# V for the next chunk is made earlier in a half, and the scale and bias of two norms move from VectorE to ScalarE

### What does this kernel compute?

```python
# x: (32, 256, 64, 2) -> token stage, for 256 steps of l and 256 channels h
V = jnp.exp(log_dA[:, :, None] * jnp.arange(L))
h = 2.0 * jnp.einsum('chn,hnl->chl', C_term, V).real        # 32 x 256 x 256

# attention-like stage (RWKV), with k, v, r and a channel mix
kvr = _layernorm(h, g1, b1) @ W_tm                           # norm 1: g1, b1
y, _ = _wkv(time_decay, time_first, k, v)                    # recurrence over time
x = h + r * y
xn = _layernorm(x, g2, b2)                                   # norm 2: g2, b2
kk = (xn @ W_cm) * cmk4 + xp4 * (1.0 - cmk4)
rr = jax.nn.sigmoid(xn * cmr + xp * (1.0 - cmr))
x = x + rr * (jnp.square(jax.nn.relu(kk)) @ W_cp)
h = _layernorm(h + x)                                        # norm 3

# feed-forward stage: five products, 256 -> 1024 -> 1024 -> 1024 -> 256
f = silu(h @ w1 * s1) * (h @ w2 * s2)
f = gelu(gelu(f @ h1 * sh1) @ h2 * sh2) @ w3 * s3
out = _layernorm(h + f)                                      # norm 4
```

### What was edited?

`V` for the next chunk is made in the early part of a half and no longer in the middle (t = 0) and at the end (t = 1): in j = 1 part 0 before the first centering and part 1 after `d_center`; in j = 0 one instruction behind each of the gates 3 to 7, and the last sum behind `b_r`. Its scratch is `e1[:, 1]` and not `Vt` from chunk 3 on, so `d_sq`, which writes `Vt`, waits for no `V` of the chunks after 2. The DMA that brings the table and the input for a chunk is issued in the half before. Scale and bias of norms 1 and 2 (two VectorE instructions each) become two ScalarE instructions each; the update of `rr` on VectorE (`b_r`) then stands further back. The variance matmul of `d` goes from behind `w5` to behind `w7` (j = 0) and from the other variances to behind `h(1,0)` (j = 1), and `b_rstd3` goes ahead of `d_rstd`.

```diff
 # DMA queue, stages(u, j)
-                if a is not None and more(a):
-                    load_a(a + 1)
...
+                if a is not None and a + 2 < CH:
+                    load_a(a + 2)
 # ScalarE
+            def a_gain(n, p):
+                after(eng, a_vec, "xn", n)
+                for h in range(CT):
+                    eng.activation(xn[:, h], xn[:, h], ACT.Identity, bias=col("b1", h),
+                                   scale=col("g1", h)).then_inc(*a_act.step(f"xg{h}"))
+
+            def b_gain(n, p):
+                after(eng, b_vec, "xn", n)
+                for h in range(CT):
+                    eng.activation(xn2[:, h], xn2[:, h], ACT.Identity, bias=col("b2", h),
+                                   scale=col("g2", h)).then_inc(*b_act.step(f"xg{h}"))
...
-                after(eng, g_vec, "vs1", min(beside(n), CH - 1))
+                after(eng, g_vec, "vs1", 2)
                 eng.activation(sq4, hres[:, slot(n)], ACT.Square).then_inc(*d_act.step("sq"))
...
+                if prev is not None:
+                    b_rstd3(prev, prev % 2)
                 if d is not None:
                     d_rstd(d, dp)
-                if prev is not None:
-                    b_rstd3(prev, prev % 2)
                 if j == 0 and a is not None:
                     a_prev(a, ap)
+                    a_gain(a, ap)
                 if C:
                     tables(GELU)
+                if j == 1 and b is not None:
+                    b_gain(b, bp)
                 if j == 0:
-                    gelu(1, 0, 1)
+                    gelu(1, 0)
+                    if b is not None:
+                        b_gain(b, bp)
+                    gelu(1, 1)
                 else:
                     gelu(2, 0, 1)
                     if a is not None:
                         a_prev(a, ap)
+                        a_gain(a, ap)
                     gelu(2, 2)
 # VectorE, a_norm and b_norm (the same for g2, b2 and xn2)
-                after(eng, a_vec, "xn", n)
-                for h in range(CT):
-                    eng.tensor_scalar(xn[:, h], xn[:, h], col("g1", h), col("b1", h), ALU.mult,
-                                      ALU.add).then_inc(*a_vec.step(f"xg{h}"))
 # VectorE, stages(u, j)
+                def v(*parts):
+                    if A and more(a):
+                        for part in parts:
+                            g_v(a + 1, int(part[1]), part[0])
...
+                if j == 1:
+                    v("a0", "c0", "s0")
                 if B:
                     b_center(b, bp)
...
-                gates(2, 3, 4, 5, 6, 7)
+                gates(2, 3)
+                if j == 0:
+                    v("a0")
+                gates(4)
+                if j == 0:
+                    v("c0")
+                gates(5)
+                if j == 0:
+                    v("s0")
+                gates(6)
+                if j == 0:
+                    v("a1")
+                gates(7)
+                if j == 0:
+                    v("c1")
+                else:
+                    v("a1", "c1", "s1")
                 if A and j == 0:
                     a_norm(a, ap)
                 if B:
                     b_norm(b, bp)
                 if D:
                     d_out(d, dp)
+                if B and j == 0:
+                    b_r(b, bp)
+                if j == 0:
+                    v("s1")
                 if A and j == 1:
                     a_norm(a, ap)
                 if prev is not None:
                     b_newton3(prev, prev % 2)
+                if B and j == 1:
+                    b_r(b, bp)
...
                 if A:
                     wkv_bb(a, ap)
-                    if more(a):
-                        g_v(a + 1, 0)
                 relu(3)
...
-                if A and more(a):
-                    g_v(a + 1, 1)
 # TensorE
-                    after(eng, a_vec, "xg1", n)
+                    after(eng, a_act, "xg1", n)
...
-                    if D:
-                        d_var(d, dp)
...
-                    w(4, 5)
+                    w(4, 5, 6, 7)
                     if D:
                         d_var(d, dp)
-                    w(6, 7)
...
                     h(1, 0)
+                    if D:
+                        d_var(d, dp)
                     h(0, 1)
```

More of the change, by code:

```diff
@@ L339, in build @@
         a_act = Line(sem("a_act"), ["x_slot", "x", "sq", "lnv", "rstd", "kp0", "kp1", "vp0", "vp1", "rp0", "rp1",
+                                    "xg0", "xg1",
                                     "thr", "d1", "d2", "lns", "ef1", "ef2", "thy0", "thy1"])
-        a_vec = Line(sem("a_vec"), ["xc", "nt", "nv", "ny", "xn", "xg0", "xg1", "v0", "v1", "r0", "r1", "k0", "k1",
+        a_vec = Line(sem("a_vec"), ["xc", "nt", "nv", "ny", "xn", "v0", "v1", "r0", "r1", "k0", "k1",
                                     "mc", "m", "d10", "d11", "sc", "s", "bb", "dl0", "dl1",
@@ L347, in build @@
                                   "mean3", "var3"])
-        b_act = Line(sem("b_act"), ["sq", "kp0", "kp1", "rp0", "rp1", "lnv", "rstd", "rr", "sq3"])
+        b_act = Line(sem("b_act"), ["sq", "kp0", "kp1", "rp0", "rp1", "lnv", "rstd", "xg0", "xg1", "rr", "sq3"])
         h_act = Line(sem("h_act"), ["lnv3", "rstd3"])
-        b_vec = Line(sem("b_vec"), ["xc", "nt", "nv", "ny", "xn", "xg0", "xg1", "r0", "r1"]
+        b_vec = Line(sem("b_vec"), ["xc", "nt", "nv", "ny", "xn", "r0", "r1"]
                      + [s for i in range(4) for s in (f"k{2*i}", f"k{2*i+1}", f"q{i}")]
@@ L641, in _ @@
             put_pass(4)
+            load_a(3)
             for r in range(RING):
@@ L1197, in opening @@
                 a_prev(0, 0)
+                a_gain(0, 0)
                 piece(16)
@@ L1219, in opening @@
                 a_rstd(1, 1)
+                b_gain(0, 0)
                 a_prev(1, 1)
+                a_gain(1, 1)
                 any_low(NPIECE - 1)
@@ L1430, in o_state, with g_v @@
                 onto(eng.tensor_copy(x1w[:, 1, :, NT], x1_first[:]), o_vec, "x1")
[L1432 to L1448, removed]
+            def g_v(n, t, *parts):
+                flat_vt = Vt[:].rearrange("p c l -> p (c l)") if n <= 2 else flat(e1[:, 1])[:, 0:QC * P]
+                vt = flat_vt.rearrange("p (q l) -> p q l", l=P)
+                for part in parts or "acs":
+                    if part == "a":
+                        if t == 0:
+                            eng.wait_ge(ld_a, 128 * (n + 1))
+                            after(eng, a_pe, "tok1", n - 1)
+                        elif n == 0:
+                            after(eng, o_pe, "tok", 0)
+                        eng.tensor_tensor(outer(V[:, t]), powers_of(t, 0), steps_of(t, 42),
+                                          ALU.mult).then_inc(*g_vec.step(f"va{t}"))
+                    elif part == "c":
+                        after(eng, g_vec, f"va{t}", n)
+                        if n > 2:
+                            after(eng, x_vec, "x1s", n - 2)
+                        eng.tensor_tensor(outer(vt), powers_of(t, 16), steps_of(t, 32), ALU.mult).then_inc(*g_vec.step(f"vc{t}"))
+                    else:
+                        after(eng, g_vec, f"vc{t}", n)
+                        eng.tensor_tensor(V[:, t], V[:, t], vt, ALU.add).then_inc(*g_vec.step(f"vs{t}"))
@@ L1450, in newton, with flat @@
+            def flat(w):
+                return w.rearrange("p l t -> p (l t)")
             def newton(line, n, y, t, tag="", stat=S_ST):
@@ L1483, in a_mix @@
                                              ALU.mult, ALU.add).then_inc(*a_vec.step(f"{name}{h}"))
-            def flat(w):
-                return w.rearrange("p l t -> p (l t)")
             def wkv_max(n, p):
@@ L1510, in wkv_bb @@
                 after(eng, a_vec, "bb", n)
+                if n >= 2 and more(n):
+                    after(eng, g_vec, "vs1", n + 1)
                 for h in range(CT):
@@ L1566, in b_norm, with b_r @@
                 eng.scalar_tensor_tensor(xn2[:], xn2[:], -0.5, both(rsB), ALU.mult, ALU.mult).then_inc(*b_vec.step("xn"))
[L1567 to L1572, removed]
+            def b_r(n, p):
+                after(eng, b_act, "xg1", n)
                 for h in range(CT):
@@ L1702, in opening @@
                 a_norm(1, 1)
+                b_r(0, 0)
                 b_relu(0, 0)
@@ L1938, in b_cm @@
                 if i == 0:
-                    after(eng, b_vec, "xg1", n)
+                    after(eng, b_act, "xg1", n)
                     if n + 1 < CH:
```

### What did one profiled run look like?

One profiled execution on the slowest core, in us unless ns is written; L12 is line 12 of the kernel. 1 busy time (PEld: TensorE's weight loads), 2 busy tenths in 40 slices (PEclk: granted clock), 3 DMA queues, 4 the chain that ended last, 5 costly groups with the idle time before them and its releaser, 6 DMA issues.

```text
span 2350.1 us, 29848 instructions
## 1 busy us (share of the span) xinstructions
PE 2196.7 (93%) x9988; PEld 1818.5 (77%) x9988; DVE 1805.4 (77%) x2860; ACT 1190.8 (51%) x1979; POOL 1081.3 (46%) x1067
## 2 busy tenths in 40 slices
PE   7678899999999999999999999999999999999997
PEld 3467778878787887878788887878878787887877
DVE  7677888887787888778788777878877787887512
ACT  5644445555555445555444555544555554445434
POOL 3843444445444444545444444534544453443433
PEclk8789999999999999999999999999999999999999
DMA  9734434444444434434443443344344434433434
GB/s 313 219 113 129 130 112 116 121 121 124 122 118 120 123 113 121 125 112 120 120 121 113 120 130 115 112 120 120 112 121 125 119 113 120 121 112 112 130 112 139
DMA packets 479852, 298.42 MB, mean 127 GB/s; under 512 B 71120, under 2 KB 472656, under 8 KB 479696
## 3 DMA queue, kind: packets, MB, share of 16 engines
q1 hardware_dynamic: 474992, 284.59, 41.4%
q10 hardware_dynamic: 4704, 11.87, 1.4%
HBM read 273.07 MB, written 23.07 MB: 126 GB/s over the span
## 4 chain that ended last, share of the span: by engine, by line
PE 65%; DVE 16%; POOL 8%; issue 6%; ACT 4%; DMA 0%; SPq 0%; ACTq 0%; POOLq 0%; DVEq 0%
PE wide L1813 42%; PE bank L1813 23%; POOL H L746 4%; DVE e L1496 2%; DVE kk L1582 2%; DVE mw L1493 1%; DVE kk L1585 1%; ACT L913 1%; DVE sw L1504 1%; DVE V L1441 1%; DVE V L1447 1%; POOL hs L733 1%; DVE e L1512 1%; DVE gt L1627 1%; ACT e L1023 1%
## 5 line engine op out<-in xcount | busy, mean ns | idle before, releaser
L746 POOL TENSOR_TENSOR G<-gt,G 128x512 fp32r<-128x512 f32 (+1 forms) x272 | 363.2, 1339 | 459.1 <-ACT gt L1082 385.8
L1813 PE MATMUL wide<-G,ring 128*128 128x512 f32 (+1 forms) x2176 | 541.4, 399 | 6.9 <-DVE G L1631 6.6
L1813 PE MATMUL wide<-H,ring 128*128 128x512 f32 (+1 forms) x2176 | 516.0, 389 | 1.8 <-ACT H L1079 1.8
L1813 PEld LDWEIGHTS wide<-G,ring 128*128 128x128 f32 x2176 | 401.2, 194 | 91.2 <-DVE G L1631 13.4
L1813 PEld LDWEIGHTS wide<-H,ring 128*128 128x128 f32 x2176 | 393.9, 189 | 79.4 <-ACT H L1079 5.1
L746 POOL TENSOR_TENSOR H<-gt,H 128x512 fp32r<-128x512 f32 (+1 forms) x136 | 194.2, 1440 | 278.1 <-ACT gt L1082 278.1
L1813 PE MATMUL wide<-hx,ring 128*128 128x512 f32 (+1 forms) x1088 | 266.3, 395 | 4.2 <-issue 2.4
L1813 PE MATMUL bank<-kk,wcs 128*128 128x256 f32 x1024 | 243.1, 380 | 6.4 <-DVE kk L1585 6.4
L1813 PE MATMUL bank<-xn,wcs 128*128 128x256 f32 x1024 | 241.6, 378 | 0.0
L1813 PEld LDWEIGHTS wide<-hx,ring 128*128 128x128 f32 x1088 | 197.5, 189 | 47.0 <-issue 2.6
L1079 ACT ACTIVATE G<-wide,prm 128x512 fp32r<-128x512 f32 (+1 forms) x136 | 89.9, 661 | 260.9 <-PE wide L1813 260.8
(11 more groups left out here) (249 smaller groups left out, 3459.0 us busy)
## 6 DMA issues: line engine op xcount, KB each, us to landing
ring<-wlo SPq DMA_DIRECT2D x680, 256.0 KB, 3.2
wcs<-w_cs SPq DMA_DIRECT2D x256, 256.0 KB, 3.6
wlo<-st_hi SPq DMA_DIRECT2D x20, 512.0 KB, 6.5
cin<-c_in SPq DMA_DIRECT2D x64, 128.0 KB, 3.1
st<-h ACTq DMA_DIRECT2D x16, 512.0 KB, 6.0
out<-hres SPq DMA_DIRECT2D x32, 256.0 KB, 3.5
tpq<-tg SPq DMA_DIRECT2D x4, 896.0 KB, 5.4
pq<-tpq SPq DMA_DIRECT2D x62, 52.0 KB, 2.5
```

The source lines that it names most:

```text
L746: eng.tensor_tensor(split_to(u, i, 1), gt[:, i % 2, 0:width(u)], split_to(u, i, 0), ALU.subtract).then_inc(*c_pool.step(f"l{i}"))
L1813: return eng.matmul(out_, w, x, start=start, stop=stop, **kws)
```

### How long did it take before?

| what | value |
|---|---|
| time, median of 3 runs | 2358.1 us |
| the profiled execution, its own time | 2351.85 us |
| its span | 2350.1 us |
| TensorE matmul (PE) busy | 2196.7 us, 93% |
| VectorE (DVE) busy | 1805.4 us, 77% |
| ScalarE (ACT) busy | 1190.8 us, 51% |
| GpSimd (POOL) busy | 1081.3 us, 46% |
| mean granted TensorE clock | 0.974 of full speed |

### What was expected?

TensorE (93% busy) bounds the kernel; its idle time and slow clock can be won. 27 + 38 + 21 + 8 - 18 - 16 = 60 us off gives 2298 us, 8 times in 10 between 2268 and 2332.

### Did it help?

The edit saved 3.1% of the run time.

The changed kernel took 2281.5 us (median of 4 runs, 2280.52 to 2284.95) against 2358.0 us for the kernel before (4 runs, 2350.75 to 2358.82): ratio 0.9685, 95% interval 0.9663 to 0.9707. In those seven the time follows the mean granted clock: 2348.8 to 2350.5 us at 0.975 to 0.976, 2351.4 us at 0.974, and 2352.8 to 2355.8 us at 0.973 to 0.972. The two profiled executions took 2351.85 and 2280.92 us (spans 2350.1 and 2279.1 us), 71 us apart, and it is these 71 us that can be accounted for line by line.

The account below looks back on a forecast made before the run.

Parts of the forecast that it names:

- The wait for V: End of half j = 0: TensorE's wait for the second part of V goes with V made early, about 27 us off.
- The clock: Behind the wait for V: 5.4 us at clock 0.53 costs 2.5 us, over 15 units 38 us, and goes too.
- The later variance matmul of norm 4: Variance sum of norm 4 (POOL hs L757): the later matmul removes most of its 21 us of waits.
- The norm 3 sum: Mean sum of norm 3: four instructions to ScalarE and V's first part out of the recurrence bring 5 to 10 us.
- The means of the next half: With V ready, GpSimd's three sums in a row become the limit: 1.2 us a unit, 18 us given back.
- The gates: Half j = 0: four V instructions ahead of the last gate lengthen the gated G wait about 1 us a unit, 16 us.

Follow-up runs that it names:

- those seven: The kernel before, unchanged, run again in the set of runs of the experiments: median 2351.4 us (7 runs, 2348.78 to 2355.76).

### Why was the prediction right, and which of its terms were off?

The prediction was 2298 us, 60 us off the time before; measured were 2281.5 us, 76.5 us off. The direction and the main mechanism held. The two largest errors were the gain by the clock, 15 us too large, and the loss at the gates, 14.5 us too large; that they cancel in the sum is luck.

**The main cause is the place of V.** VectorE made the second part of V at the end of half j = 0, and TensorE, the engine that bounds the kernel, waited for it in 15 units, about 2 us in most of them (26.8 us in all), and then often ran at the lower of its two clock levels. With V alone put back in the changed kernel the time rose by 47.1 us, to 2328.6 us. With V left early and a wait of about the same length put at that place by three extra VectorE sums, it rose by 41.7 us, to 2323.2 us, with 31.0 us of wait and 21.0 us more of PE busy time; 11.0 us of waits for means behind it went in return. So it is the wait, and what the clock does behind it, and not VectorE's load as such: 53 us more of it elsewhere, by scale and bias put back on VectorE, cost 0.7 us.

**The wait for V, forecast 27 us off.** It was 26.8 us before and is gone.

**The clock, forecast 38 us.** This term was mis-sized. It took the loss behind one wait (2.5 us, from a stretch of 5.4 us at clock 0.53) for all 15 units. That unit was one of the worst: of 14 such places behind 250 us, four kept the full clock, seven had 0.79 over 8 us (1.7 us lost each) and three 0.58 or 0.59 (3.3 us lost each). From 250 us on the low clock cost 23.0 us before and nothing after (PE's busy time times what the granted clock lacked to 1.00, in stretches of 2 us). That the low clock follows the wait held: with the artificial wait it cost 21.5 us again, with V alone put back 16.2 us, while the norm 4 wait put back, without the wait for V, left the clock at 1.00. The Trainium skill ("TensorE: Matmul & The Clock Gate", "Part 1: The HAM clock gate") says that a monitor of TensorE's activity switches between half and full clock, with no level between. By that rule 0.79 and 0.58 are full and half clock mixed within the 8 us, and the trace agrees: in stretches of 2 us behind a wait for V it reads 0.50 from 1024 to 1028 us and 1.00 from 1030 us, and eight matmuls took 3.76 us there and 2.10 us at the same place after.

**The later variance matmul of norm 4, forecast 21 us.** The wait fell by 18.6 us (21.1 to 2.5 us), and with this part alone put back the kernel took 21.1 us more, of which this wait is 13.7 us and the rest small shares of other waits and of PE's busy time.

**The norm 3 sum, forecast 5 to 10 us, by fewer VectorE instructions and by the first part of V out of the recurrence.** It came to 12.0 us (29.4 to 17.4 us), nearly all of it by V: with V back in its places the wait was 28.6 us, and with scale and bias back on VectorE it stayed at 17.5 us. That the move to ScalarE helps was the wrong half of this step; put back alone it changed the time by 0.7 us, within the spread. It relieved an engine (VectorE, 53 us of busy time) whose load set no wait of TensorE there.

**The means of the next half, forecast 18 us given back.** They gave back 11.9 us (the sum `t` for norm 1 6.6, the sum `hs` for norm 4 9.6 - 4.3 = 5.3), 0.4 to 0.5 us each in nearly every unit, as GpSimd makes three sums one after the other in front of them. The third sum, `kk` for norm 2, ends no wait there; its 1.4 us more (10.3 to 11.7) lie in the start-up.

**The gates, forecast 16 us given back.** This step failed. The wait for the gated G went from 6.6 to 8.1 us, 1.5 us in all. By itself the early V costs more: with V alone put back the wait was 0.4 us, so V adds 7.7 us, half of the forecast, and the 6.6 us there before went with another part of the change. Scale and bias put back on VectorE left it at 8.3 us, so it is hardly that part; the late variance matmul is the likely one, which no run shows alone. V costs less than was forecast because the four V instructions ahead of the last gate mostly fell into time in which VectorE waited for ScalarE's `sil`. VectorE in the gates of one unit of the changed kernel (start, us, work, idle before; the V instruction is the row of line 1474):

```profile
944.17 0.75 DVE L1651 SCALAR_TENSOR_TENSOR gt<-wide,prm,sil 128x512 f32<-128x512 f32 x1 [0.19 <-ACT sil L1082]
944.95 0.47 DVE L1655 CAST G<-gt 128x512 fp32r<-128x512 f32 x1
945.35 0.68 DVE L1474 TENSOR_TENSOR e<-pq 128x512 f32<-128x512 f32 x1
946.03 0.75 DVE L1651 SCALAR_TENSOR_TENSOR gt<-wide,prm,sil 128x512 f32<-128x512 f32 x1
```

and GpSimd beside it:

```profile
941.26 1.29 POOL L748 TENSOR_TENSOR G<-gt,G 128x512 fp32r<-128x512 f32 x1 [0.80 <-DVE G L1655]
...
945.50 1.68 POOL L748 TENSOR_TENSOR G<-gt,G 128x512 fp32r<-128x512 f32 x1 [0.36 <-DVE G L1655]
947.54 1.68 POOL L748 TENSOR_TENSOR G<-gt,G 128x512 fp32r<-128x512 f32 x1 [0.36 <-DVE G L1655]
```

The forecast had charged 1.8 us for a V instruction beside GpSimd work. In the kernel before, such a V instruction started at 1018.44 us, right behind this one of GpSimd:

```profile
1018.41 1.28 POOL L746 TENSOR_TENSOR H<-gt,H 128x512 fp32r<-128x512 f32 x1
```

Here V began first, at 945.35 us, and took 0.68 us, and it was GpSimd's instruction that grew, from 1.29 to 1.68 us, where it had idle time to spare. (The first V instruction of this unit began behind one of GpSimd and took 1.22 us.) VectorE's wait for `sil` fell from 76.3 to 26.6 us. The Trainium skill ("SBUF — State Buffer", "SBUF: two separate sides") says that a VectorE instruction with two SBUF inputs and a GpSimd one that reads SBUF lock each other out for a whole instruction, and that the one which starts first has it. The trace agrees on which of the two pays: V took 1.80 us behind a GpSimd start before the change and 0.68 us ahead of one here. GpSimd's price is smaller than a whole block would make it: it started 0.53 us before V ended and grew by 0.39 us.

Summed with the measured sizes: 26.8 (V) + 23.0 (clock) + 18.6 (norm 4 variance) + 12.0 (norm 3 sum) + 3.9 (the squared gate `kk`, 6.4 to 2.5, not in the forecast) - 11.9 (means) - 1.4 (`kk` in the start-up) - 1.5 (gates) = 69.5 us, of 71.0 us between the two spans. The further 5 us between 71 and the 76.5 us of the medians lie in the runs of the kernel before, whose medians in the two sets of runs were 2358.0 and 2351.4 us. Within the second set its runs are longer the lower their mean granted clock (2348.8 us at 0.975, 2355.8 us at 0.972); why the clock falls more often in one run than in another stays open.

### What carries over to other kernels?

On an in-order engine, work for the next step that hangs on nothing of this one belongs in a gap where that engine waits for another, not at the end, where the bounding engine stands waiting; here that alone was worth 47 of 2329 us, 16 of them by the clock. Moving work off a busy engine is worth nothing where its load ends no wait of the bounding one: 53 us of VectorE time taken away gave 0.7 us. A loss seen in one unit is not to be multiplied by the number of units before several others have been read.

### What did the runs show of the hardware that was not expected?

- A wait of about 2 us behind small matmuls (256 and 64 columns) was enough to bring the clock to its lower level, but not each time: behind 10 of 12 such waits in the kernel before, 11 of 14 with the wait put back by extra sums, and 7 of 14 with V alone put back, each time with the same instructions and waits alike within 0.02 us. What decides between them was not settled.
- So the same kernel's time varies with it: in the seven runs of the kernel before, from 2348.8 us at a mean clock of 0.975 to 2355.8 us at 0.972.
- Waits of 0.4 to 0.5 us each, two or three within 10 us, left the clock at 1.00 from 250 us to 2260 us in the changed kernel. The length of a wait does not decide alone: one of 1.99 us at 262 us left it at 1.00 too, while in the run with scale and bias back on VectorE a wait as long, at 261 us, was followed by 0.58. In the kernel before, 14 waits of 1.46 to 1.51 us behind feed-forward matmuls left it at 1.00 each time.
- The price of VectorE and GpSimd meeting fell on the one that started second: a V instruction took 1.80 us behind a GpSimd start, and 0.68 us ahead of one that then took 1.68 us and not 1.29 us.
